# Attention's normalisation and the tables of layer 3 of a graph network: three stages over tiles made one pipeline

## What was changed

The three stages become one phase, written out step by step over 49 tiles without loops. In step s VectorE and ScalarE divide, add and take the statistics of tile s (two heads each), ScalarE normalises tile s-7, TensorE turns tile s-8, and so on to tile s-15, whose message rows VectorE completes. The scales are worked out for seven tiles at once. The bias of the first product enters TensorE's sum as three bf16 parts (one matmul over three rows), split by VectorE in step 2; VectorE adds the message bias. The attention sums are cleared group by group and used again as layer 3's sums. The product with `W_mp` reads `Hh` turned directly, without the copy of the row tile.

```diff
@@ build @@
-        m_t = dram("m_t", (NP, D))
+        m_t = dram("m_t", (RT * P, D))
...
         with Sums(env, "b2", WZ):
             attention(env)
-            add_attention(env)
-        till_2.close()
-        with Sums(env, "b3"):
             layer3_tables(env)
+            env["sums"] = env["sums"][:, :, :].rearrange("p t d -> p (t d)")[:, 0:NT * D].rearrange(
+                "p (t d) -> p t d", d=D)
             layer3_sums(env)
...
-def add_attention(env):
...
+TB, STEP_BIAS3 = 7, 2
+NORM, TURN, COPY, OUT1, SHAPED, TURN2, COPY2, OUT2, EVICT = range(TB, TB + 9)
...
+        rows, rowsT, rowsT2 = ph.sb("rows", [P, 2, D]), ph.sb("rowsT", [P, 2, 2, P]), ph.sb("rowsT2", [P, 2, 2, P])
+        o = ph.sb("o", [P, 3, D])
+        psT, psA, psU, psM = ([ph.ps(f"{n}{i}", [P, 512]) for i in range(2)] for n in ("psT", "psA", "psU", "psM"))
...
+                for n in range(RT // TB):
+                    a, b = n * TB * WZ, min((n + 1) * TB * WZ, NT * D)
+                    pool.wait_ge(added, TB * (n + 1))
+                    pool.memset(words[:, a:b], 0.0).then_inc(clear, 1)
+                pool.memset(words[:, RT * WZ:NT * D], 0.0).then_inc(clear, 1)
...
+                sp.wait_ge(split, 1)
+                for q in range(3):
+                    sp.dma_start(b3[q:q + 1, :], parts[:, q, :]).then_inc(ld, 16)
+                for t in range(RT):
+                    sp.wait_ge(ready, t + 1)
+                    sp.dma_start(env["m_t"][t * P:(t + 1) * P, :], o[:, t % 3, :]).then_inc(stored[t % 3], 16)
...
+                def weights(n):
+                    d = sums[:, n * TB:(n + 1) * TB, :].rearrange("p t (h f) -> p t h f", h=H)[:, :, :, F]
+                    c(v.tensor_scalar(den[:, :, :], d, 0.0, None, ALU.is_le))
+                    c(v.tensor_tensor(den[:, :, :], den[:, :, :], d, ALU.add))
+                    v.reciprocal(rec[:, n * TB:(n + 1) * TB, :], den[:, :, :]).then_inc(weight, 1)
+                    v.wait_ge(weight, n + 1)
+                def add_rows(t):
+                    x = tile_of(X, t)
+                    s = tile_of(sums, t).rearrange("p (h f) -> p h f", h=H)
+                    c(v.tensor_tensor(ot[:, t % 3, half:D].rearrange("p (h f) -> p h f", f=F), s[:, H // 2:H, 0:F],
+                                      rec[:, t, H // 2:H].unsqueeze(2).to_broadcast([P, H // 2, F]), ALU.mult))
+                    v.wait_ge(heads, t + 1)
+                    v.tensor_tensor(x, x, ot[:, t % 3, :], ALU.add).then_inc(added, 1)
+                    v.wait_ge(added, t + 1)
+                    v.bn_stats(tile_of(env["stats"], t), x).then_inc(st, 1)
+                def variance(n):
...
+                def scales(n):
+                    r = slice(n * TB, (n + 1) * TB)
+                    v.wait_ge(rooted, n + 1)
+                    c(v.reciprocal(env["rstd"][:, r], std[:, r]))
+                    v.scalar_tensor_tensor(out=env["nmr"][:, r], in0=mean[:, r], scalar=-0.5, in1=env["rstd"][:, r],
+                                           op0=ALU.mult, op1=ALU.mult).then_inc(scaled, 1)
+                def shape(t):
+                    v.wait_ge(product, t + 1)
+                    prelu(v, c, tile_of(Hh, t), psA[t % 2][:, 0:D], alpha[:, :], tmp[:, t % 2, :]).then_inc(shaped, 1)
+                def bias_parts():
+                    v.wait_ge(bl, 16)
+                    for q in range(3):
+                        c(v.tensor_copy(parts[:, q, :], b[:, :]))
+                        c(v.tensor_tensor(b[:, :], b[:, :], parts[:, q, :], ALU.subtract))
+                    v.sem_inc(split, 1)
+                def m_rows(t):
+                    v.wait_ge(product2, t + 1)
+                    wait(v, stored[t % 3], 16 * (t // 3))
+                    v.tensor_tensor(o[:, t % 3, :], psM[t % 2][:, 0:D], bias_mp[:, :], ALU.add).then_inc(ready, 1)
+                for s in range(RT + EVICT):
+                    if s < RT:
+                        if s % TB == 0:
+                            weights(s // TB)
+                        add_rows(s)
+                        if s == STEP_BIAS3:
+                            bias_parts()
+                        if s % TB == TB - 1:
+                            variance(s // TB)
+                    if s == SHAPED:
+                        v.wait_ge(ld, 112)
+                    if 0 <= s - SHAPED < RT:
+                        shape(s - SHAPED)
+                    if s < RT and s % TB == TB - 1:
+                        scales(s // TB)
+                    if 0 <= s - EVICT:
+                        m_rows(s - EVICT)
+                def head_rows(t):
+                    act.wait_ge(weight, t // TB + 1)
+                    wait(act, added, t - 2)
+                    for h in range(H // 2):
+                        last = act.activation(ot[:, t % 3, h * F:(h + 1) * F], sums[:, t, h * (F + 1):h * (F + 1) + F],
+                                              ACT.Copy, scale=rec[:, t, h:h + 1])
+                    last.then_inc(heads, 1)
+                def roots(n):
+                    r = slice(n * TB, (n + 1) * TB)
+                    act.wait_ge(summed, n + 1)
+                    act.activation(std[:, r], var[:, r], ACT.Sqrt, bias=env["eps_c"][:, 0:1]).then_inc(rooted, 1)
+                def norm(t):
+                    act.wait_ge(scaled, t // TB + 1)
+                    wait(act, turned, t - 1)
+                    normed(env, act, rows[:, t % 2, :], t).then_inc(normed3, 1)
...
+                for s in range(RT + COPY2):
+                    if s < RT:
+                        head_rows(s)
+                    if 0 <= s - NORM < RT:
+                        norm(s - NORM)
+                    if 0 <= s - COPY < RT:
+                        copy(s - COPY)
+                    if 0 <= s - COPY2 < RT:
+                        copy2(s - COPY2)
+                    if s % TB == TB - 1 and s < RT:
+                        roots(s // TB)
...
+                def first_product(t):
+                    pe.wait_ge(copied, t + 1)
+                    wait(pe, shaped, t - 1)
+                    pe.matmul(psA[t % 2][:, 0:D], one[:, :], b3[:, :], start=True, stop=False)
+                    for k in range(2):
+                        last = pe.matmul(psA[t % 2][:, 0:D], rowsT[:, t % 2, k, :], w1[:, k, :], start=False, stop=(k == 1))
+                    last.then_inc(product, 1)
...
+                for s in range(TURN, RT + OUT2):
+                    if 0 <= s - TURN < RT:
+                        turn(s - TURN)
+                    if s == OUT1:
+                        pe.wait_ge(ld, 112)
+                        pe.wait_ge(const, 1)
+                    if 0 <= s - OUT1 < RT:
+                        first_product(s - OUT1)
+                    if 0 <= s - TURN2 < RT:
+                        turn_h(s - TURN2)
+                    if 0 <= s - OUT2 < RT:
+                        second_product(s - OUT2)
```

More of the change, by code:

```diff
@@ L2213, in prelu @@
     return v.scalar_tensor_tensor(out=out, in0=x, scalar=0.0, in1=tmp, op0=ALU.max, op1=ALU.add)
+TB, STEP_BIAS3 = 7, 2
+NORM, TURN, COPY, OUT1, SHAPED, TURN2, COPY2, OUT2, EVICT = range(TB, TB + 9)
 def layer3_tables(env):
[L2218 to L2254, removed]
+    nc, A, X, Hh, sums = env["nc"], env["A"], env["X"], env["Hh"], env["sums"]
+    words = sums[:, :, :].rearrange("p t d -> p (t d)")
+    half = D // 2
+    with Phase(nc, "t3") as ph:
+        w1, w2 = ph.sb("w1", [P, 2, D]), ph.sb("w2", [P, 2, D])
+        b, parts = ph.sb("b", [1, D]), ph.sb("parts", [1, 3, D], BF16)
+        b3, one = ph.sb("b3", [3, D], BF16), ph.sb("one", [3, P], BF16)
+        bias_mp = ph.sb("bias_mp", [P, D])
+        alpha, tmp = ph.sb("alpha", [P, D]), ph.sb("tmp", [P, 2, D])
+        den, rec = ph.sb("den", [P, TB, H]), ph.sb("rec", [P, RT, H])
+        ot = ph.sb("ot", [P, 3, D])
+        var, mean, dif, std = (ph.sb(n, [P, NT]) for n in ("var", "mean", "dif", "std"))
+        rows, rowsT, rowsT2 = ph.sb("rows", [P, 2, D]), ph.sb("rowsT", [P, 2, 2, P]), ph.sb("rowsT2", [P, 2, 2, P])
+        o = ph.sb("o", [P, 3, D])
+        psT, psA, psU, psM = ([ph.ps(f"{n}{i}", [P, 512]) for i in range(2)] for n in ("psT", "psA", "psU", "psM"))
+        ld, const, link, weight, heads, added, st, clear = (ph.sem(n) for n in (
+            "loaded", "const", "link", "weights_ready", "heads_ready", "added", "stats", "cleared"))
+        bl, split = ph.sem("biases_in"), ph.sem("biases_split")
+        summed, rooted, scaled = (ph.sem(n) for n in ("var_ready", "std_ready", "scales_ready"))
+        normed3, turned, copied, product, shaped = (ph.sem(n) for n in (
+            "rows_normed", "rows_turned", "rows_copied", "products", "h_ready"))
+        turned2, copied2, product2, ready = (ph.sem(n) for n in ("h_turned", "h_copied", "m_products", "m_ready"))
+        stored = [ph.sem(f"stored{i}") for i in range(3)]
@@ L2257, in _ @@
             def _(pool):
-                pool.memset(env["sums"][:, :, :], 0.0).then_inc(clear, 1)
```

(78 more changed lines are left out.)

## The computation

```python
out = segment_sum(alpha[:, :, None] * z[src], dst)      # attention, 4 heads of 64; alpha = ex / denom[dst]
x = x + out.reshape(N, H * F)
h = jnp.maximum(_layernorm(x), 0.0)
h = prelu(h @ W_pre + b_pre, alpha_pre)                 # layer 3
m = h @ W_mp + b_mp
agg = segment_sum(m[senders], receivers)
h2 = prelu(agg, alpha_mp) + h
x = x + relu(h2 @ W_post + b_post)
```

## The kernel as it stood

| | before |
|---|---|
| time, median of 3 | 4283.86 us (4283.57 to 4285.67) |
| profiled execution: its time / its span | 4285.38 / 4283.6 us |
| busy over the span: TensorE, VectorE, ScalarE, GpSimd | 76%, 67%, 35%, 63% |
| mean granted TensorE clock | 0.783 |
| the stretch that the change rewrites | about 2943 to 3159 us |

### One profiled run, no edit

The page is one execution under the profiler, slowest core; times in us unless marked ns, Lnnn a source line. Parts: engine busy times, 40 slices in busy tenths (PEclk is TensorE's granted clock), DMA queues, the critical chain, the costliest instruction groups (busy, mean ns, idle before and its releaser), DMA issues. The chain is left out here.

```text
span 4283.6 us, 63783 instructions
## 1 busy us (share of the span) xinstructions
PE 3258.2 (76%) x10667; PEld 1862.2 (43%) x10668; DVE 2852.0 (67%) x7677; ACT 1496.7 (35%) x4084; POOL 2697.6 (63%) x2865
## 2 busy tenths in 40 slices
PE   3699996777777777567777777773788888788887
PEld 2464443444444444344444444442554444444443
DVE  9666545666666666577788788888645555555555
ACT  3533332222222222277777777773420000000000
POOL 0541215777777777577777777771137777777776
PEclk9999998788787888767777776776887676767776
DMA  2334444333333333344444444440033333333333
GB/s 77 105 115 158 162 157 122 111 110 111 111 111 110 112 111 110 101 137 131 137 137 131 137 137 137 131 137 19 16 108 111 110 110 110 110 111 110 110 109 99
DMA packets 201936, 490.49 MB, mean 115 GB/s; under 512 B 53647, under 2 KB 93572, under 8 KB 201788
## 3 DMA queue, kind: packets, MB, share of 16 engines
q0 software_dynamic: 133568, 366.25, 30.2%
q1 hardware_dynamic: 68220, 122.78, 8.2%
HBM read 408.04 MB, written 86.13 MB: 115 GB/s over the span
## 5 line engine op out<-in xcount | busy, mean ns | idle before, releaser
L1774 DVE TENSOR_TENSOR b_sums<-b_sums,a_ps 128x256 f32 x1764 | 742.3, 421 | 569.3 <-PE a_ps L1781 549.7
L1740 POOL DMA_INDIRECT a_G<-m_t,a_r_idx x882 | 839.6, 952 | 329.4 <-issue 246.7
L1740 POOL DMA_INDIRECT Hh<-rel_t,a_r_idx x882 | 841.2, 954 | 324.9 <-issue 239.9
L1340 POOL DMA_INDIRECT Hh<-z_t,at_r_idx x882 | 840.9, 953 | 270.5 <-issue 251.3
L1781 PE MATMUL a_ps<-a_G,a_S 128*128 128x256 f32 x1764 | 818.9, 571 | 204.8 <-DVE a_S L1766 81.9
L1781 PE MATMUL a_ps<-Hh,a_S 128*128 128x256 f32 x1764 | 706.5, 500 | 297.0 <-issue 110.2
L1654 PE MATMUL at_ps<-Hh,at_S 128*128 128x260 f32 x1764 | 767.5, 563 | 170.3 <-DVE b_sums L1484 104.9
L1781 PEld LDWEIGHTS a_ps<-a_G,a_S 128*128 128x128 f32 x1764 | 379.2, 260 | 614.5 <-DVE a_S L1766 285.5
L1781 PEld LDWEIGHTS a_ps<-Hh,a_S 128*128 128x128 f32 x1764 | 342.4, 232 | 609.2 <-issue 256.5
L1654 PEld LDWEIGHTS at_ps<-Hh,at_S 128*128 128x128 f32 x1764 | 368.4, 257 | 324.8 <-DVE Hh L1474 107.6
L1484 DVE TENSOR_TENSOR b_sums<-b_sums,at_ps 128x260 f32 x882 | 373.9, 424 | 117.9 <-DVE b_sums L1484 45.4
(11 more groups left out here) (378 smaller groups left out, 3790.1 us busy)
## 6 DMA issues: line engine op xcount, KB each, us to landing
rel_t<-t_o SPq DMA_DIRECT2D x98, 512.0 KB, 2.6
at_drow<-item_ldst_d SPq DMA_DIRECT2D x49, 576.0 KB
Hh<-rel_t,a_r_idx POOLq DMA_INDIRECT x882, 2.7
Hh<-z_t,at_r_idx POOLq DMA_INDIRECT x882
a_G<-m_t,a_r_idx POOLq DMA_INDIRECT x882, 2.8
z_t<-a_o SPq DMA_DIRECT2D x49, 132.0 KB, 2.0
h_d<-Hh SPq DMA_DIRECT2D x5, 1280.0 KB
m_t<-m_o SPq DMA_DIRECT2D x50, 128.0 KB, 1.7
```

The source lines that it names most:

```text
L1340: pool.indirect_dma_start(out=G[:, b, k, :], out_offset=None, in_=env["z_t"][:, :], in_offset=bass.IndirectOffsetOnAxis(ap=r_idx[:, b, k:k ...
L1740: pool.indirect_dma_start(out=self.G[:, k, :], out_offset=None, in_=self.table[:, :], in_offset=bass.IndirectOffsetOnAxis(ap=self.r_idx[:, ...
L1774: v.tensor_tensor(to, to, self.ps[k % NS][:, :], ALU.add).then_inc(self.added, 1)
```

## On the chip

The edit saved 1.6% of the run time.

| | before | after |
|---|---|---|
| time, median | 4284.62 us (4283.57 to 4285.67, 4 runs) | 4217.91 us (4214.7 to 4221.15, 4 runs) |
| profiled execution: its time / its span | 4285.38 / 4283.6 us | 4214.7 / 4212.9 us |
| mean granted TensorE clock | 0.783 | 0.785 |
| first VectorE instruction after attention to VectorE's first in `layer3_sums` | 215.5 us | 150.6 us |

The ratio is 0.9844, with a 95% interval of 0.9831 to 0.9856: the kernel is 66.7 us faster. It became 64.9 us shorter. Each kernel's stretch is read from one trace. The spans of the two profiled executions differ by 70.7 us, but the one of after is the fastest of its four runs.

A forecast was written before the change was run, and what follows sets the result against it. VectorE was taken to bound the new phase: 157 us, plus 12 for the drain and 5 for start and end, 174 us, 41 less than before, or 4243 us; with 4 us for the low clock, 4247 us, range 4228 to 4268.

The forecast's parts named there:

- Faster, by overlap of three stages that each left engines idle: Old stages of 65.0, 80.3 and 69.7 us in series become one overlapped stretch, 41 us less; chance 0.93 faster.
- VectorE needs 3.2 us a tile and sets the pace, 157 us: New phase: VectorE, taken as busiest engine, needs 1.85 plus 1.35 us a tile, 157 us for 49 tiles.
- 1.85 us on dividing, adding and statistics of a tile: VectorE's first part, tiles handled singly, half the heads on ScalarE: 1.85 us, where the old stage took 1.23 us.
- 1.35 us for the prelu and the message add: VectorE's two prelu instructions of 0.425 us and one message add of that size, with issue gaps: 1.35 us.
- TensorE is close behind with 2.8 us a tile: New phase: TensorE needs 1.38 + 1.24 us a tile as in the old stages, with the bias matmul about 2.8.
- Filling and draining cost 17 us beyond VectorE's work: Ends of the new phase: drain of some 15 steps about 12 us, start and end about 5 us.
- 4 us for TensorE's low clock, and 4324 us if it stayed there: TensorE at low clock for some tiles: 4 us; staying there: 4.8 us a tile, 4324 us; chance 0.04 slower.
- ScalarE with 1.8 us a tile is no limit: New phase: ScalarE needs 0.86 us for norm and copy, 0.34 second copy, about 0.6 two heads: 1.8 us.

## Review

### Why the prediction was right about the overlap and wrong about pace and size

The main cause of the measured 66.7 us is overlap: VectorE's part (dividing, adding, statistics), during which TensorE did nothing for 65 us, now runs under TensorE's two products. With the same new instructions but the three parts one after the other the kernel took 4275.85 us beside 4279.74 before, and its stretch 211.4 us against 150.6; with only VectorE's part run ahead and the products overlapped, 210.5 us. So 60 of the 64.9 us are the overlap of that part with the products, 0.9 us is the overlap of the products with each other, and about 4 us net are changed work and boundaries. These shares hold in this order of counting; work that went can be worth more once the engines overlap, as the bias below shows.

- **Faster, by overlap of three stages that each left engines idle:** right.
- **VectorE needs 3.2 us a tile and sets the pace, 157 us:** this is the step that failed. VectorE's six instructions come round in 2.23 us, and what is done once for seven tiles adds about 0.3, some 2.5 us in all; the first prelu instruction and the last of the 49 lie 121.9 us apart, 2.54 us a tile. The prediction put 1.85 us on dividing, adding and statistics of a tile, 0.6 us more than the 1.23 us that the old stage took, an allowance for handling tiles singly with no measurement behind it. In the overlapped phase this part took 1.11 us and the 0.3; even alone, with the three parts one after the other, it took 75.8 us for 49 tiles, 1.55 each. It counted 1.35 us for the prelu and the message add; they take 1.12, since an instruction that depends on nothing just before it starts 0.34 us after its neighbour and not the recorded 0.42 us. The Trainium skill, in "VectorE: DVE Perf Modes", section "The DRAIN you can't avoid", says that an instruction that is not held starts before the flush of the one in front of it is over; the trace agrees, with 0.34 us from start to start.
- **TensorE is close behind with 2.8 us a tile:** the right neighbour, and the wrong order. TensorE needs 2.57 us and its products hardly waited. Taking 0.42 us a tile off VectorE (ScalarE copied the message rows out) changed the stretch from 150.6 to 150.4 us; taking the bias matmul off TensorE brought it to 144.4; both together to 136.0. TensorE paces the phase and VectorE follows so closely that it takes over within 6 us of gain. The 2.8 is two errors that partly cancel. The busy time of the old stages, 1.38 and 1.24 us a tile, counts matmuls at the low clock and the recorded tail of each product, in which the engine can already start the next: a product recorded as 1.03 us is followed after 0.87 us. At full clock the two turns and products together need 2.17 us, not 2.62. The bias matmul, put at 0.2 us, cost 0.41. The Trainium skill, in "TensorE: Matmul & The Clock Gate", section "Step-by-step: what each phase is for", has the drain of one matmul overlapping the fill of the next; the trace agrees, with a start 0.16 us before the recorded end.
- **Filling and draining cost 17 us beyond VectorE's work:** too little. Of the 150.6 us, 20.5 lie before the first prelu and 8.2 after the last, 28.7 in all. Together: 157 + 17 = 174 us were forecast, 121.9 + 28.7 = 150.6 measured. The pace was mis-sized by 35 us, and the fill and the end gave 12 of them back. With VectorE as the pace the fill is VectorE's own work and costs little; with TensorE as the pace the 18 us in which it waits for the first normalised tile are lost. Whether a smaller first group than seven tiles shortens them was not tried.
- **4 us for TensorE's low clock, and 4324 us if it stayed there:** it didn't. The granted clock was 0.50 in the 18 us in which TensorE had only six short matmuls, 0.57 in the next six, and 1.00 from 2966 to 3072 us. In those 106 us it had 104.88 us of work. But it did not need so dense a feed to stay at 2.4 GHz: with the bias added by VectorE instead, VectorE set the pace, TensorE had 89.36 us of work in 110, and the granted clock was 1.00 there too. So the low clock does not come back either where VectorE is the slower engine by that much.
- **ScalarE with 1.8 us a tile is no limit:** right; it was busy 63.70 of 96.60 us in the steady part, 1.7 us a tile.

Bringing the first product's bias in through TensorE is part of the gain, though a small one. With the bias added by VectorE as before, the stretch took 159.5 us and the kernel 4222.89 us: the matmul is worth 8.9 us of the stretch in a phase in which the two engines are nearly in balance.

### What to carry to other kernels

When one stage belongs to a single engine and the next to another, find the engine that sits idle in each and compare the sum of the stages with the load of the busiest engine: here 215.5 us in series against about 126 plus a fill. Take an engine's load per tile from the distance between the starts of like instructions in a row that doesn't wait, not from recorded durations or busy time: these made the prelu and message add 0.2 us a tile too heavy, and the two turns and products 0.45 us. An allowance with no measurement behind it, here the 0.6 us for handling tiles singly, can outweigh both. And in a pipeline in which two engines lie within 0.1 us a tile of each other, relieving one brings little (0.2 and 6.2 us), relieving both brings more than the sum (14.6 us).

### What the runs showed of the hardware

A small matmul of another type between float32 ones cost more than its record. The bf16 bias matmul over three rows is recorded as 0.28 us, and the product starts 0.21 us after it. But with it the gap between the turn and what follows is 0.32 us where it was 0.21, and the product after it lasts 0.96 us until the next turn where it was 0.87; altogether a tile took 2.58 us with it and 2.17 without (with the message rows also taken off VectorE), 0.41 us for that one matmul. Whether the change of type or the switch of weights causes the rest was not tried.

The first part tile by tile, with half of the heads on ScalarE, was longer when it ran alone than five tiles at a time on VectorE (75.8 us against 65.0). Once it ran under TensorE, 0.42 us a tile less on VectorE changed the stretch by only 0.2 us, so there its length cost next to nothing; groups of five inside the pipeline were not tried.
